# A transformer layer on eight cores: the last butterflies of z and the first part of the down projection by halves of the tokens

### Which function is being tuned?

```python
def fwht(x):                       # Walsh-Hadamard over the last axis, butterflies a+b, a-b
    ...
    return x / sqrt(n)

def ffn(input):                    # HIDDEN 2048, INTER 8192, SCALE 64
    x = fwht(input * SU_ug) / SCALE
    x_up = x @ W_up.T * (Wscale_ug[:INTER] * SCALE)
    x_gate = x @ W_gate.T * (Wscale_ug[INTER:] * SCALE)
    x = silu(x_gate) * x_up        # z
    x = fwht(x * SU_dp) / SCALE
    return x @ W_down.T * (Wscale_dp * SCALE)

xn = layernorm(x)
x = x + attention(xn) + ffn(xn)    # sliding window of 512, 16 heads, RoPE, LoRA
```

### What was edited?

Tile 63 goes through the Hadamard matmul and ScalarE's copy by halves of 512 tokens, the first half inside the last up matmuls. Its first seven pairs are done on the first half before the last product; after it come, in turn for each group of eight tiles, the butterflies of the first half and those of the second (the seven leading pairs of the second half behind the first group's first half). In the first six slices of each chunk the down projection goes through a slice's eight tiles for tokens 0 to 511 and then for tokens 512 to 1023.

```diff
@@ -117,39 +117,50 @@
 
 
 
-    at, made, fresh = list(range(places)), [0] * places, [True] * places
-    spare = [(s, 0) for s in spares]
+
+    at = [list(range(places)) for _ in range(2)]
+    made = [[0] * places for _ in range(2)]
+    fresh = [[True] * places for _ in range(2)]
+    spare = [[(s, 0) for s in spares] for _ in range(2)]
     ops, n, k = [], 0, 0
     while k < len(pairs):
         block = pairs[k:k + 1]
-        if k + 1 < len(pairs) and pairs[k + 1][0] == pairs[k][0] and not set(pairs[k + 1][1:]) & set(pairs[k][1:]):
+        if (k + 1 < len(pairs) and pairs[k + 1][0] == pairs[k][0] and pairs[k + 1][3] == pairs[k][3]
+                and not set(pairs[k + 1][1:3]) & set(pairs[k][1:3])):
             block = pairs[k:k + 2]
         k += len(block)
         subs = []
-        for slot, a, b in block:
-            sp, free = spare.pop(0)
+        for slot, a, b, halves in block:
             n += 1
-            first = [t for t in (a, b) if fresh[t]]
-            fresh[a] = fresh[b] = False
-            ops.append((slot, "sub", sp, at[a], at[b], first, max(made[a], made[b], free)))
+            taken = [spare[h].pop(0) for h in halves]
+            sp, free = taken[0][0], max(f for _, f in taken)
+            h0 = halves[0]
+            first = [t for t in (a, b) if fresh[h0][t]]
+            done = max([free] + [made[h][t] for h in halves for t in (a, b)])
+            for h in halves:
+                fresh[h][a] = fresh[h][b] = False
+            ops.append((slot, halves, "sub", sp, at[h0][a], at[h0][b], first, done))
             subs.append((n, sp))
-        for (slot, a, b), (sub_n, sp) in zip(block, subs):
+        for (slot, a, b, halves), (sub_n, sp) in zip(block, subs):
             n += 1
-            ops.append((slot, "add", at[a], at[a], at[b], [], sub_n))
-            spare.append((at[b], n))
-            at[b] = sp
-            made[a], made[b] = n, sub_n
-    return ops, at, made
+            h0 = halves[0]
+            ops.append((slot, halves, "add", at[h0][a], at[h0][a], at[h0][b], [], sub_n))
+            for h in halves:
+                spare[h].append((at[h][b], n))
+                at[h][b] = sp
+                made[h][a], made[h][b] = n, sub_n
+    return ops, at[0], made
 
 
 def _x_plan():
 
     slots = [16 * g + j for g in (1, 2) for j in (3, 6, 7, 8, 9, 10, 11, 14)]
     pairs = [(a, a + (1 << s)) for s in range(4) for a in range(16) if not a >> s & 1]
-    return [(slots[n // 2], a, b) for n, (a, b) in enumerate(pairs)]
+    return [(slots[n // 2], a, b, (0, 1)) for n, (a, b) in enumerate(pairs)]
 
 
 def _z_plan():
+
 
     ready, plan = [], []
     for m in range(64):
@@ -160,17 +171,21 @@
                     break
                 base, half = q + 1 - (2 << s), 1 << s
                 ready += [(base + k, base + k + half) for k in range(half)]
-        plan += [(m, a, b) for a, b in ready[:4]]
+        plan += [(m, a, b, (0, 1)) for a, b in ready[:4]]
         ready = ready[4:]
-    ready.append((62, 63))
-    ready += [(60, 62), (61, 63)]
-    ready += [(56 + k, 60 + k) for k in range(4)]
+    assert not ready
+    lead = [(62, 63), (60, 62), (61, 63)] + [(56 + k, 60 + k) for k in range(4)]
+    plan += [(64, a, b, (0,)) for a, b in lead]
     order = []
     for k in range(8):
-        ready += [(48 + k, 56 + k), (32 + k, 48 + k), (40 + k, 56 + k)]
-        ready += [(k, 32 + k), (16 + k, 48 + k), (8 + k, 40 + k), (24 + k, 56 + k)]
+        part = [(48 + k, 56 + k), (32 + k, 48 + k), (40 + k, 56 + k)]
+        part += [(k, 32 + k), (16 + k, 48 + k), (8 + k, 40 + k), (24 + k, 56 + k)]
         order += [k, 32 + k, 16 + k, 48 + k, 8 + k, 40 + k, 24 + k, 56 + k]
-    return plan + [(64, a, b) for a, b in ready], order
+        plan += [(65, a, b, (0,)) for a, b in part]
+        if k == 0:
+            plan += [(65, a, b, (1,)) for a, b in lead]
+        plan += [(65, a, b, (1,)) for a, b in part]
+    return plan, order
 
 
 JSEQ = _z_plan()[1]
@@ -446,7 +461,7 @@
             sy.dma_start(out=masks_s, in_=masks_d).then_inc(d_mask, 16)
 
             for f in range(16):
-                sy.wait_ge(v_bf, XMADE[f])
+                sy.wait_ge(v_bf, XMADE[0][f])
                 sy.dma_start(out=x1scr_d[:, f * 1024:(f + 1) * 1024], in_=xplace[XAT[f]]).then_inc(d_x1st, 16)
             sy.wait_ge(d_x1st, 256)
             for n in range(14):
@@ -757,6 +772,12 @@
                                   start=True, stop=True)
                 mm.then_inc(t_h, 1)
 
+            def had_last(half):
+                t.wait_ge(v_z, 127 + half)
+                t.wait_ge(a_zh, 63)
+                t.matmul(bank(6 + half), h128_s, zplace[63][:, half * 512:half * 512 + 512],
+                         start=True, stop=True).then_inc(t_h, 1)
+
             for m in range(64):
                 for half in range(2):
                     for kd, kind in enumerate("ug"):
@@ -773,38 +794,44 @@
                                 t.wait_ge(d_x1a, 14 * 16)
                             if r == 0 and f == 14:
                                 t.wait_ge(d_x1b, 32)
+                            if r == 254 and f == 10:
+                                had_last(0)
                             c0 = f * 256 + m % 2 * 128
                             mm = t.matmul(bank(r % 6), wslot(s, c0, c0 + 128), x1_tile(f, half * 512, 512),
                                           start=(f == 0), stop=(f == 15))
                         mm.then_inc(t_r, 1)
-                if m >= 1:
+                    if half == 0 and m == 63:
+                        had(62)
+                if 1 <= m < 63:
                     had(m - 1)
-            had(63)
+            had_last(1)
 
             t.wait_ge(a_g, 128)
             for cc in range(4):
                 for sl in range(6):
                     s = weights(("d", cc * 8 + sl))
-                    for jj in range(8):
-                        j = JSEQ[sl * 8 + jj]
-                        if cc == 0:
-                            t.wait_ge(v_pair, ZMADE[j])
-                        for tt in range(8):
-                            if sl == 0 and jj == 0 and cc == 0 and tt == 6:
-                                t.wait_ge(a_zh, 64)
-                            if sl == 0 and jj == 0 and cc >= 1:
-                                t.wait_ge(v_de, 8 * (cc - 1) + tt + 1)
-                            mm = t.matmul(bank(tt), zplace[ZAT[j]][:, tt * 128:(tt + 1) * 128],
-                                          wslot(s, jj * 512, jj * 512 + 512),
-                                          start=(sl == 0 and jj == 0), stop=False)
+
+                    for half in range(2):
+                        for jj in range(8):
+                            j = JSEQ[sl * 8 + jj]
+                            if cc == 0:
+                                t.wait_ge(v_pair, ZMADE[half][j])
+                            for tt in range(4 * half, 4 * half + 4):
+                                if sl == 0 and jj == 0 and cc == 0 and tt == 6:
+                                    t.wait_ge(a_zh, 65)
+                                if sl == 0 and jj == 0 and cc >= 1:
+                                    t.wait_ge(v_de, 8 * (cc - 1) + tt + 1)
+                                mm = t.matmul(bank(tt), zplace[ZAT[j]][:, tt * 128:(tt + 1) * 128],
+                                              wslot(s, jj * 512, jj * 512 + 512),
+                                              start=(sl == 0 and jj == 0), stop=False)
                     mm.then_inc(t_dj, 1)
                 for tt in range(8):
                     for sl in (6, 7):
                         s = weights(("d", cc * 8 + sl))
                         for jj in range(8):
                             j = JSEQ[sl * 8 + jj]
-                            if cc == 0 and tt == 0:
-                                t.wait_ge(v_pair, ZMADE[j])
+                            if cc == 0 and tt % 4 == 0:
+                                t.wait_ge(v_pair, ZMADE[tt // 4][j])
                             mm = t.matmul(bank(tt), zplace[ZAT[j]][:, tt * 128:(tt + 1) * 128],
                                           wslot(s, jj * 512, jj * 512 + 512),
                                           start=False, stop=(sl == 7 and jj == 7))
@@ -930,7 +957,7 @@
                     v.wait_ge(v_rc, i + 1)
                     v.tensor_scalar(ebuf[i % 2], ebuf[i % 2], smax_s[:, 4 + i % 2: 5 + i % 2], None,
                                     op0=ALU.mult).then_inc(v_nrm, 1)
-                for slot, op, o, x, y, first, done in XOPS:
+                for slot, halves, op, o, x, y, first, done in XOPS:
                     if slot != k:
                         continue
                     for f in first:
@@ -955,15 +982,19 @@
                 v.tensor_add(dst, dst, bank((NU + n) % 3)).then_inc(v_oadd, 1)
 
 
-            def pair(op, o, x, y, first, done):
-                for m in first:
-                    v.wait_ge(a_zh, m + 1)
-                if done:
```

(40 more changed lines are left out.)

### Where does the old version spend its time?

How to read it: one execution, slowest core, us unless ns; L and a number is a source line. 1 busy time by engine, 2 the same in 40 slices (tenths; PEclk the granted TensorE clock), 3 DMA queues, 4 the chain that set the end, 5 groups by cost and what they waited for, 6 DMA issues and landing times.

```text
span 2232.3 us, 32379 instructions; the slowest of 8 cores (2211.4 to 2232.3 us)
## 1 busy us (share of the span) xinstructions
PE 2140.4 (96%) x11672; PEld 1090.8 (49%) x11672; DVE 847.0 (38%) x1619; ACT 575.4 (26%) x944; POOL 77.0 (3%) x148
## 2 busy tenths in 40 slices
PE   2889999999999999999999999999999699999999
PEld 1544666567766434444444444444444344444444
DVE  6645775654565421122241214431412492010101
ACT  2544556665666501111111111111111100000000
POOL 1000000000000000000000000000000000000000
PEclk9878999999999999999999999999999899999999
DMA  8322234222234676433333333434444534646461
GB/s 232 96 53 51 45 67 105 47 50 39 39 53 93 150 203 146 75 71 71 71 72 72 73 73 72 73 74 76 76 76 76 132 57 91 135 93 137 93 137 51
DMA packets 40600, 195.31 MB, mean 87 GB/s; under 512 B 4800, under 2 KB 5312, under 8 KB 23296
## 3 DMA queue, kind: packets, MB, share of 16 engines
q0 software_dynamic: 18992, 134.95, 34.3%
q1 hardware_dynamic: 21456, 58.29, 7.7%
HBM read 307.18 MB, written 20.97 MB: 147 GB/s over the span
## 4 chain that ended last, share of the span: by engine, by line
PE 93%; DVE 2%; issue 2%; ACT 1%; DMA 1%; SPq 0%; DVEq 0%; ACTq 0%
PE pU L777 20%; PE pL L777 13%; PE pU L589 13%; PE pU L573 7%; PE pM L777 6%; PE pU L797 6%; PE pU L649 4%; PE pL L797 4%; PE pN L797 4%; PE pM L797 2%; PE pU L808 2%; PE pN L632 2%; PE pM L618 2%; PE pL L607 1%; PE pN L808 1%
## 5 line engine op out<-in xcount | busy, mean ns | idle before, releaser
L777 PE MATMUL pU<-rx,rw 128*128 128x512 bf16 x2064 | 457.8, 380 | 3.0 <-DMA rx<-x1scr 3.0
L589 PE MATMUL pU<-big,rw 128*128 128x512 bf16 x1280 | 324.8, 391 | 0.0
L777 PEld LDWEIGHTS pU<-rx,rw 128*128 128x128 bf16 x2064 | 202.2, 98 | 248.1 <-issue 6.3
L777 PE MATMUL pL<-rx,rw 128*128 128x512 bf16 x1360 | 303.8, 379 | 0.0
L976 DVE SCALAR_TENSOR_TENSOR big<-pU,wscup_su,gring 128x512 bf16<-128x512 f32 x86 | 64.6, 751 | 442.4 <-ACT gring L1110 425.8
L777 PEld LDWEIGHTS pL<-rx,rw 128*128 128x128 bf16 x1360 | 133.1, 98 | 160.5
L573 PE MATMUL pU<-rw,big 128*128 128x256 bf16 x1536 | 203.5, 281 | 0.0
L589 PEld LDWEIGHTS pU<-big,rw 128*128 128x128 bf16 x1280 | 119.3, 100 | 118.7 <-issue 33.2
L797 PE MATMUL pU<-rw,big 128*128 128x512 bf16 x552 | 150.5, 382 | 16.1 <-DVE big L966 16.1
L915 DVE CUSTOM_DVE_ANT_0 pL<-pL,rx 128x640 f32<-128x640 f32 x128 | 106.5, 832 | 144.9 <-PE pL L608 144.5
L573 PEld LDWEIGHTS pU<-rw,big 128*128 128x128 bf16 x1536 | 149.0, 101 | 24.4 <-issue 2.0
(11 more groups left out here) (175 smaller groups left out, 1970.3 us busy)
## 6 DMA issues: line engine op xcount, KB each, us to landing
rw<-wupT POOLq DMA_DIRECT2D x32, 1024.0 KB, 10.1
rw<-wgT POOLq DMA_DIRECT2D x32, 1024.0 KB, 11.5
rw<-wdT POOLq DMA_DIRECT2D x32, 1024.0 KB, 8.9
big<-xs SPq DMA_DIRECT2D x8, 1024.0 KB, 7.7
rw<-wkT POOLq DMA_DIRECT2D x8, 1024.0 KB, 10.1
rw<-wvT POOLq DMA_DIRECT2D x8, 1024.0 KB, 9.9
rw<-wqT POOLq DMA_DIRECT2D x8, 1024.0 KB, 9.9
big<-xs SPq DMA_DIRECT2D x16, 512.0 KB, 23.4
```

Of the source, the lines that this page charges most:

```text
L589: t.matmul(bank(bk), wslot(s, f * 256 + a * 128, f * 256 + a * 128 + 128), h_tile(f, hc, 512), start=(f == 0), stop=False)
L777: mm = t.matmul(bank(r % 6), wslot(s, c0, c0 + 128), x1_tile(f, half * 512, 512), start=(f == 0), stop=(f == 15))
```

### How fast was the old version?

| | |
|---|---|
| measured time | 2226.89 us (median; lowest 2226.7) |
| profiled execution | 2233.82 us; span of its slowest core 2232.3 us (cores 2211.4 to 2232.3) |
| TensorE busy | 2140.4 us, 96% of the span |
| VectorE busy | 847.0 us, 38% |
| ScalarE busy | 575.4 us, 26% |
| down projection, L797: idle ahead of its matmuls | 16.1 us, ended by VectorE L966 |
| granted TensorE clock, 1750.0 to 1764.5 us / 1764.5 to 1783.2 / 1783.2 to 1787.0 / 1787.0 to 1791.0 / from 1791.0 | 1.00 / 0.58 / 0.50 / 0.88 / 1.00 |

### What happened to the run time?

The kernel now needs 0.5% less time.

The changed kernel takes 2215.96 us (median) against 2226.89: a ratio of 0.995, 95% interval 0.9939 to 0.9961, so 10.9 us or half a per cent faster (8.7 to 13.6 us by the interval).

What follows compares the result with a forecast made beforehand. TensorE was taken to bound the kernel (busy 96%), idling for VectorE before the projection; ending the first weight slice at 1788.3 instead of about 1799 us gave a gain of 8 to 11 us: 2217 us, range 2213 to 2224.

Steps and rivals of the forecast that it cites:

- The cost of an operation: VectorE's butterflies: a half saves about 0.26 us, 0.34 apart instead of 0.60; fourteen halves about 5.2 us, nine 3.6.
- Nothing given back later: Weight slices after the first: VectorE needs 10.4 us for each, TensorE 13.8, so the gain stays.
- The term that was off: Projection's first slice: first 32 matmuls about 7 us, then 3 us wait; gain 8 to 11, lower if slow matmuls stay.
- The forecast's own sum: First weight slice: TensorE starts at 1771.2, second half ready at 1781.3 after a 3 us wait, slice ends at 1788.3.
- 1799 less 1788.3: End of the projection's first weight slice: about 1799 us before the change, 1788.3 forecast with it.
- The other side: First weight slice: two interruptions keep TensorE at half clock, 64 matmuls at 0.43 us, ending about 1799; 2228 us, no separate chance.

### Why was the prediction right?

**The cause.** Before, TensorE stood still for 16.1 us ahead of the down projection, behind VectorE's last butterflies over whole tiles. With the change it starts on the first 512 tokens 5.5 us after its last up/gate matmul, instead of 18.7, while VectorE makes the other 512. This takes 11.6 us out of the stretch from the last up/gate matmul to the end of the first weight slice (34.8 us before, 22.5 after, and 0.65 us of Hadamard matmuls moved ahead of it). The prediction was a gain of 8 to 11 us and a time of 2217 us; 2215.96 was measured, 10.9 us under the kernel before (ratio 0.995, 0.9939 to 0.9961).

**Which part did it.** Three things work together, and each kernel that leaves one out keeps less than half of the 11.6 us. With the butterflies and the projection by halves, but the last tile whole and late, the trace is 5.2 us shorter in this stretch; with the early first half of the last tile alone, 4.1 us; with the whole change but the projection over whole tiles again, 3.2 us. The last one is the most telling: VectorE did the same halves at the same pace, but TensorE started 15.6 us after its last up/gate matmul instead of 5.5, because its first tile needed both halves. The measured times of these three (ratios 0.9997, 1.0002 and 1.0, each within about 0.3 or 0.4%) exclude the full gain for each; the parts of 3 to 5 us are read from the traces, not from the times; the lowest times, 2220.9, 2220.1 and 2222.6 us against 2224.7, point the same way.

**The cost of an operation.** The forecast took the 426 ns of another 512-column addition in the same kernel, and so 0.34 us from start to start, or 0.54 where one waits for the one before it. The halves then took 418 ns, 0.336 and 0.53 apart; 14 of them took 5.09 us (forecast 5.2). Two halves cost 0.67 us where a whole takes 0.60, so each operation split in two costs VectorE some 0.07 us more. The Trainium skill ("VectorE: DVE Perf Modes", the section on the TRN2 errata) says that an operation on SBUF pays a fixed cost each time, so many small tiles pay it more often; the trace agrees, with these 0.07 us.

**Nothing given back later.** The forecast set VectorE's 10.4 us for each further group against TensorE's 13.8. VectorE took 10.2 for 28 halves (1840.57 to 1850.72), which is what a group needs, and the profile shows no wait of the projection behind butterflies after the second half of the first slice. From the last up/gate matmul to the end, the cores at full clock took 455.5 to 455.8 us after, and the eight cores 467.6 to 468.2 before: 12.4 us less in the median, 11.7 without the 0.65 us of moved Hadamard matmuls.

**The term that was off.** The forecast gave TensorE's first 32 matmuls 7 us and then a wait of 3 us for the second half, and called the gain smaller, 8 us, if the first matmuls stayed slow. They stayed slow: the 32 took 10.0 us on the profiled core (1844.19 to 1854.18), at a granted clock of 0.50 at first, which is the lower of its two levels, 1.2 GHz. But the gain was the upper end, 11 us, because the second half comes 15.6 us after the last up/gate matmul whatever TensorE does before: slow matmuls fill the time of the wait, which was 0.18 us. The forecast's own sum, with 3 us to spare there, already said so. The cores of one execution show the exchange: with a slow stretch of 3.1 us the wait was 1.77 us, with a longer one 0.18, and the slice ended at 22.55 and 22.54 us. Before, the slow matmuls lay behind the wait, where they cost 1.7 to 2.4 us (64 matmuls took 15.4 to 16.2 us on the eight cores, 13.8 at 0.215 each); that this cost is gone is part of the 11.6 us. With useless matmuls that kept TensorE busy ahead of the projection, its first matmuls ran at full clock, the wait became 3.09 us, as first forecast, and the slice ended no earlier (23.96 us).

**Two smaller errors that nearly cancel.** The forecast had ScalarE's copy of the first half done 3.1 us before the end of the last up/gate matmul; it was done 4.1 us before it (1834.06 + 0.58 against 1838.72). Mainly for this TensorE started 5.5 us after that point, not 6.7, and the second half came at 15.6, not 16.8: 1.2 us in favour of the change. Against it the forecast left out the three Hadamard matmuls that move ahead of that point, 0.65 us. That the sum's 10.7 us (1799 less 1788.3) and the measured 10.9 differ by only 0.2 us is in part luck.

**The other side.** The forecast's strongest way to no gain was TensorE at half clock through the whole first slice. It was at half clock for some 5 us of it and back at 1.00 on the profiled core 2.9 us before the second half began (1851.5 against 1854.36).

### What carries over to other kernels?

When one engine waits for the last results of another, split both the producer's order and the consumer's order by the same independent dimension, here tokens: halves made in time are worth little if the consumer's first step still asks for both. Price the smaller operation from a row of the same kernel, and check that the producer's pace at the smaller size (10.2 us here) stays under the consumer's (13.8). Slow matmuls ahead of a wait that another engine ends cost nothing as long as they end before it (10.0 of 10.2 us here), so do not add them to the sum; behind the wait they cost 1.7 to 2.4 us here.

### What did the hardware show?

TensorE's clock at such a handover is not the same from core to core: after idle stretches of 2.2 and 2.9 us, with one matmul between, one core of the changed kernel ran slowly for 3.1 us and another for more than 5 us. Windows of the changed kernel (core 6) and then of the kernel with useless matmuls in these two stretches (core 1), columns: stretch, length, busy time of TensorE, its weight loads, VectorE, ScalarE and GpSimd, granted clock, DMA share, GB/s:

```profile
1838.70:1844.20 5.50, 0.40 (x3) 0.13 (x3) 5.29 (x15) 1.27 (x2) 0.53 (x1) 0.92 0.97 180
1844.20:1849.50 5.30, 5.30 (x13) 1.87 (x14) 5.09 (x16) 0.00 (x0) 0.00 (x0) 0.50 1.00 257
1851.50:1861.30 9.80, 9.62 (x46) 4.18 (x45) 9.49 (x28) 0.00 (x0) 0.00 (x0) 1.00 0.69 233
```

```profile
1771.70:1778.60 6.90, 6.88 (x32) 3.04 (x32) 6.69 (x20) 0.00 (x0) 0.00 (x0) 1.00 1.02 220
1781.90:1785.00 3.10, 3.10 (x8) 1.07 (x9) 2.89 (x9) 0.00 (x0) 0.00 (x0) 0.54 0.88 223
```

Matmuls in place of the two idle stretches kept the clock at 1.00, but the single wait of 3.09 us that followed brought it to 0.54, and the slow matmuls then stood behind the wait, where nothing hid them: the slice ended 1.4 us later. After a wait of 1.60 us on one core of the kernel that leaves the last tile whole and late the clock stayed at full level: its second half ran at 1.00 and took 6.9 us. The Trainium skill ("TensorE: Matmul & The Clock Gate", Part 1) says that the throttled clock is the default and that activity releases it; the trace agrees, with 0.50 after the idle time and 1.00 from 1851.5 on.
